# Normalised rows kept in DRAM between two phases, and masked copies of q made by ScalarE

**Profile.** How to read it: one execution, slowest core, us unless ns; L and a number is a source line. 1 busy time by engine, 2 the same in 40 slices (tenths; PEclk the granted TensorE clock), 3 DMA queues, 4 the chain that set the end, 5 groups by cost and what they waited for, 6 DMA issues and landing times.

```text
span 916.1 us, 22380 instructions
## 1 busy us (share of the span) xinstructions
PE 794.8 (87%) x8130; PEld 498.4 (54%) x8130; DVE 743.8 (81%) x2009; ACT 433.7 (47%) x929; POOL 522.4 (57%) x698
## 2 busy tenths in 40 slices
PE   3777888785989898989989998989898989989895
PEld 2656656573555465545555555555555645555553
DVE  1488888886698888888888898888888888888775
ACT  3388888833344343434443434444443434343441
POOL 4146676656366564657574655556565557574642
PEclk9799999995899997999999999999997999999998
DMA  9111122102000000000101000000000000000000
GB/s 271 37 32 52 48 58 56 51 24 58 1 13 25 13 25 13 25 12 25 32 6 36 12 25 13 25 12 25 13 25 12 25 13 25 20 17 25 2 13 12
DMA packets 31580, 28.10 MB, mean 31 GB/s; under 512 B 1360, under 2 KB 25968, under 8 KB 31472
## 3 DMA queue, kind: packets, MB, share of 16 engines
q1 hardware_dynamic: 29696, 20.98, 8.5%
q10 hardware_dynamic: 1776, 5.70, 2.0%
HBM read 18.29 MB, written 8.39 MB: 29 GB/s over the span
## 4 chain that ended last, share of the span: by engine, by line
PE 57%; POOL 13%; DVE 11%; issue 10%; ACT 8%; DMA 0%; POOLq 0%; DVEq 0%; ACTq 0%
PE bank L1211 11%; PE bank L1114 10%; POOL t L1450 6%; PE bank L1088 5%; PE bank L1159 5%; PE bank L1139 4%; PE bank L1153 4%; POOL pat L1419 3%; DVE acc L1664 3%; PE bank L1126 2%; DVE ms L1548 2%; PE bank L1169 2%; PE bank L1219 2%; ACT kTm L694 2%; DVE pT L853 2%
## 5 line engine op out<-in xcount | busy, mean ns | idle before, releaser
L1419 POOL TENSOR_SCALAR_AFFINE_SELECT pat<-pat 128x512 f32<-128x512 f32 x256 | 207.1, 834 | 206.1 <-ACT pat L1333 206.0
L1333 ACT ACTIVATE pat<-bank 128x512 f32<-128x512 f32 x256 | 138.8, 593 | 176.1 <-PE bank L1114 173.6
L1664 DVE SCALAR_TENSOR_TENSOR acc<-bank,w,acc 128x128 f32<-128x128 f32 x448 | 156.8, 350 | 24.6 <-PE bank L1211 10.9
L1211 PE MATMUL bank<-mexp,y1T 128*128 128x512 f32 x256 | 158.5, 704 | 8.3 <-DVE acc L1664 8.3
L1114 PE MATMUL bank<-qm,b_kT 32*32 32x512 f32 (+3 forms) x2048 | 145.5, 447 | 13.7 <-ACT pat L1333 12.0
L1211 PEld LDWEIGHTS bank<-mexp,y1T 128*128 128x128 f32 x256 | 43.3, 206 | 73.8 <-issue 32.9
L1351 ACT ACTIVATE zT<-bank 128x128 f32<-128x128 f32 x64 | 17.7, 277 | 131.3 <-PE bank L1159 131.3
L1153 PEld LDWEIGHTS bank<-fqT,state 128*128 128x128 f32 x480 | 64.2, 199 | 28.0 <-issue 27.9
L1159 PE MATMUL bank<-pat,vm 128*32 128x128 f32 x2048 | 70.0, 278 | 0.0
L1139 PEld LDWEIGHTS bank<-qkv,fk 128*128 128x128 f32 x480 | 61.5, 200 | 7.7 <-issue 7.7
L1139 PE MATMUL bank<-qkv,fk 128*128 128x128 f32 x480 | 64.2, 283 | 0.0
(11 more groups left out here) (152 smaller groups left out, 1594.5 us busy)
## 6 DMA issues: line engine op xcount, KB each, us to landing
xs<-x_dram SPq DMA_DIRECT2D x16, 256.0 KB
y_scratch<-y SPq DMA_DIRECT2D x16, 256.0 KB
b_xs<-x_dram SPq DMA_DIRECT2D x16, 256.0 KB, 3.2
b_y<-y_scratch SPq DMA_DIRECT2D x16, 256.0 KB, 2.8
out_dram<-outs SPq DMA_DIRECT2D x16, 256.0 KB, 2.4
w1T<-w1T_dram ACTq DMA_DIRECT2D x4, 512.0 KB, 11.7
w<-w_dram ACTq DMA_DIRECT2D x4, 512.0 KB, 13.2
pack_weights<-pack_weights_dram ACTq DMA_DIRECT2D x1, 634.0 KB, 7.8
```

Of the source, the lines that this page charges most:

```text
L1211: nc.tensor.matmul(to[:], y1T[b.parity][:, c * P:(c + 1) * P], mexp[:, half * 512:(half + 1) * 512], start=True, stop=True)\
L1333: nc.scalar.activation(pat[c % 2][:, g * GA:(g + 1) * GA, :].rearrange("p j q -> p (j q)"), S_BANKS[k][:], ACT.Square, scale=1.0 / DA).the ...
L1419: nc.gpsimd.affine_select(out=heads, in_=heads, compare_op=ALU.is_ge, fill=zero, base=0, pattern=[[0, GA], [1, P]], channel_multiplier=-1) ...
L1664: nc.vector.scalar_tensor_tensor(out=acc[e % 2][:, c, :], in0=src[:, k * D:(k + 1) * D], scalar=w[b.parity][:, c, e:e + 1], in1=prior, op0 ...
```

**Starting point.**

| quantity | value |
|---|---|
| median of 3 runs (lowest to highest) | 917.5 us (915.2 to 919.6) |
| profiled execution, its own time | 917.81 us |
| span of its profile | 916.1 us |
| TensorE matmul busy | 794.8 us, 87% |
| VectorE busy | 743.8 us, 81% |
| GpSimd busy | 522.4 us, 57% |
| ScalarE busy | 433.7 us, 47% |
| chain that ended last | TensorE 57%, GpSimd 13%, VectorE 11%, issue 10%, ScalarE 8% |
| mean granted TensorE clock | 0.931 of full speed |

**Computes.**

```python
xn  = layernorm(x)                       # 8192 rows of 128
# branch 1, over the 512 positions of each of the 16 sequences: 16 heads of 8
q, k, v = split(xn @ W + b)              # q, k: rmsnorm per head, then rotary embedding
z   = (square(q @ k.T / 8) * causal) @ v
a   = xn + z @ Wo.T
# branch 2: softmax attention along the first axis (16 long), 4 heads of 32, then experts
y1  = layernorm(xn + softmax_attention(xn)) * g1 + b1
out = x + a + layernorm(y1 + experts(y1)) * g2 + b2     # top 1 of 8 experts, with a capacity
```

**Patch.** The first phase stores its normalised rows to a second DRAM tensor, from two buffers in place of one; the second phase loads them (two buffers as well) and no longer computes statistics, inverse root and rows. ScalarE writes the four masked copies of q directly out of the PSUM bank, with the mask as its per-partition scale; the plain copy of q and VectorE's four products are gone.

```diff
+    t["xn"] = nc.dram_tensor("xn_scratch", (LB, NS, D), F32, kind="Internal").ap()
...
         for o in range(2, 6):
             soft.load(Batch(0, o))
+            soft.store_xn(Batch(0, o - 2))
         for i in range(NB // 2 - 3):
             for o in two:
                 soft.load(Batch(i, o + 6))
+                soft.store_xn(Batch(i, o + 4))
                 soft.store(Batch(i, o))
+        for o in range(NB - 2, NB):
+            soft.store_xn(Batch(0, o))
         for o in two:
             squared.load_x(Batch(0, o))
+        soft.all_xn_stored()
+        for o in two:
+            squared.load_xn(Batch(0, o))
...
                 squared.load_x(Batch(i, o + 2))
+                squared.load_xn(Batch(i, o + 2))
                 squared.load_y1(Batch(i, o + 2))
...
+    def store_xn(b):
+        sp.wait_ge(s["xn"].sem, s["xn"].by(b))
+        sp.dma_start(nv[b.number], xn[b.parity][:].rearrange("p t d -> p (t d)")).then_inc(xn_stored[b.parity], 16)
...
     def norm(b):
...
+        if b.number >= 2:
+            act.wait_ge(xn_stored[b.parity], 16 * (b.number // 2))
...
+    def load_xn(b):
+        if not (isinstance(b.i, int) and b.number < 2):
+            sp.wait_ge(s["xxn"].sem, s["xxn"].by(b.prev().prev()))
+            sp.wait_ge(s["xT"].sem, s["xT"].by(b.prev().prev()))
+        sp.dma_start(xn[b.parity][:], nv[b.number]).then_inc(xn_loaded[b.parity], 16)
...
     def pe_xT(b, turn):
-        pe.wait_ge(s["xn"].sem, s["xn"].by(b))
+        pe.wait_ge(xn_loaded[b.parity], 16 * (b.number // 2 + 1))
...
-    def act_qT(b, turn):
+    def act_qm(b, turn):
         act.wait_ge(passed, turn.full)
-        act.wait_ge(s["qm"].sem, s["qm"].by(b.prev()))
-        nc.scalar.activation(qT[:], turn.to[:], ACT.Copy).then_inc(s["qT"].sem, 1)
+        act.wait_ge(s["s_full"].sem, s["s_full"].by(b.prev().prev()))
+        for j in range(GA):
+            nc.scalar.activation(qm[b.parity][:, j, :], turn.to[:], ACT.Copy, scale=jmask[:, j:j + 1]).then_inc(s["qm"].sem, 1)
...
-    def pool_rstd(b):
...
-    def dve_stats(b):
...
-    def dve_xn(b):
...
-    def dve_qm(b):
-        dve.wait_ge(s["qT"].sem, s["qT"].by(b))
-        dve.wait_ge(s["pat"].sem, s["pat"].by(b.prev().prev()))
-        for j in range(GA):
-            nc.vector.tensor_scalar(qm[b.parity][:, j, :], qT[:], jmask[:, j:j + 1], None, ALU.mult).then_inc(s["qm"].sem, 1)
```

More of the change, by code:

```diff
@@ L108, in build @@
 def build(nc, t):
+    t = dict(t)
+    t["xn"] = nc.dram_tensor("xn_scratch", (LB, NS, D), F32, kind="Internal").ap()
     ctx = ExitStack()
@@ L278, in _ @@
         squared.act_double(b0)
-        squared.act_qT(b0, T("q'"))
+        squared.act_qm(b0, T("q'"))
         squared.act_kT(b0, T("k'"))
@@ L314, in _ @@
         s13, s14, s15, s16 = after_loop
-        squared.pool_rstd(b0)
         soft.pool_step(s13)
@@ L324, in _ @@
         squared.pool_res(b0)
-        squared.pool_rstd(Batch(0, 1))
         soft.front_free(pool)
@@ L334, in _ @@
         squared.pool_body(Batch(LASTB, -1), zero)
-        squared.pool_body(Batch(LASTB, 0), zero, more=1)
+        squared.pool_body(Batch(LASTB, 0), zero)
         last_b = Batch(LASTB, 1)
-        squared.pool_body(last_b, zero, more=0)
+        squared.pool_body(last_b, zero, more=False)
         squared.pool_rstd2(last_b)
@@ L358, in _ @@
         s13, s14, s15, s16 = after_loop
-        squared.dve_stats(b0)
         soft.dve_step(s13)
-        squared.dve_xn(b0)
         soft.dve_step(s14)
@@ L377, in _ @@
         squared.dve_rope(b0)
-        squared.dve_qm(b0)
-        squared.dve_stats(Batch(0, 1))
         soft.front_free(dve)
@@ L382, in _ @@
         squared.dve_fk(b0, 0)
-        squared.dve_xn(Batch(0, 1))
         squared.dve_fk(b0, 1)
@@ L393, in _ @@
         squared.dve_body(Batch(LASTB, -1), TURNS)
-        squared.dve_body(Batch(LASTB, 0), TURNS, more=1)
+        squared.dve_body(Batch(LASTB, 0), TURNS)
         last_b = Batch(LASTB, 1)
-        squared.dve_body(last_b, LAST, more=0)
+        squared.dve_body(last_b, LAST, more=False)
         squared.dve_ym(last_b, Turn(last_b, LAST, "bias"))
@@ L537, in softmax_attention @@
         m[k] for k in ("ident", "ipT", "opT", "bcol", "pbcol", "ln", "mhalf", "lneps", "blockmask"))
-    x, y1_dram = t["x"], t["y1"]
+    x, y1_dram, xn_dram = t["x"], t["y1"], t["xn"]
     sb, sem = m["sb"], m["sem"]
@@ L551, in softmax_attention @@
     nb = sb("nb", [P, TT])
-    xn = sb("xn", [P, TT, D])
+    xn = [sb(f"xn{i}", [P, TT, D]) for i in two]
     xT = [sb(f"xT{i}", [P, TT * P]) for i in two]
@@ L577, in softmax_attention @@
     stored = [Signal(sem(f"a_y1_stored{i}"), 0) for i in two]
+    xn_stored = [sem(f"a_xn_stored{i}") for i in two]
     zeroed = sig("a_zeroed")
@@ L586, in softmax_attention @@
     yv = y1_dram.rearrange("l (g n t) d -> g n l (t d)", t=TT, n=8)
+    nv = xn_dram.rearrange("l (g n t) d -> g n l (t d)", t=TT, n=8)
     B_XT, B_Q, B_K, B_V, B_S, B_O, B_Y = *bank[0:6], bank[6:8]
@@ L597, in load, with all_xn_stored @@
         sp.dma_start(xs[b.parity][:].rearrange("p t d -> p (t d)"), xv[b.number]).then_inc(x_loaded[b.parity].sem, 16)
+    def store_xn(b):
+        sp.wait_ge(s["xn"].sem, s["xn"].by(b))
+        sp.dma_start(nv[b.number], xn[b.parity][:].rearrange("p t d -> p (t d)")).then_inc(xn_stored[b.parity], 16)
+    def all_xn_stored():
+        for o in two:
+            sp.wait_ge(xn_stored[o], 16 * (NB // 2))
     def store(b):
@@ L612, in turn_x @@
         for c in range(TT):
-            last = nc.tensor.transpose(B_XT[:, c * P:(c + 1) * P], xn[:, c, :], ident[:])
+            last = nc.tensor.transpose(B_XT[:, c * P:(c + 1) * P], xn[b.parity][:, c, :], ident[:])
         last.then_inc(s["xT_full"].sem, 1)
@@ L713, in norm @@
         act.wait_ge(s["xT_full"].sem, s["xT_full"].by(b.prev()))
+        if b.number >= 2:
+            act.wait_ge(xn_stored[b.parity], 16 * (b.number // 2))
         for c in range(TT):
-            nc.scalar.activation(xn[:, c, :], xs[b.parity][:, c, :], ACT.Identity, bias=nb[:, c:c + 1],
+            nc.scalar.activation(xn[b.parity][:, c, :], xs[b.parity][:, c, :], ACT.Identity, bias=nb[:, c:c + 1],
                                  scale=rstd[:, c:c + 1]).then_inc(s["xn"].sem, 1)
@@ L902, in softmax_attention @@
     phase.store = store
+    phase.store_xn = store_xn
+    phase.all_xn_stored = all_xn_stored
     phase.all_stored = all_stored
@@ L939, in squared_attention_and_experts @@
     upper, ones, first, mhalf, lneps, eps, carry = (m[k] for k in ("upper", "ones", "first", "mhalf", "lneps", "eps", "carry"))
-    x, y1_dram, out = t["x"], t["y1"], t["out"]
+    x, xn_dram, y1_dram, out = t["x"], t["xn"], t["y1"], t["out"]
     H2 = 2 * HA
@@ L964, in squared_attention_and_experts @@
     qr = sb("qr", [P, TT, 2 * D])
-    qT = sb("b_qT", [P, TT * P])
     qm = [sb(f"qm{i}", [P, GA, TT * P]) for i in two]
@@ L971, in squared_attention_and_experts @@
     xs = [sb(f"b_xs{i}", [P, TT, D]) for i in two]
-    stats, mv, rstd = sb("b_stats", [P, TT, 6]), sb("b_mv", [P, TT, 2]), sb("b_rstd", [P, TT])
-    xn = sb("b_xn", [P, TT, D])
+    xn = [sb(f"b_xn{i}", [P, TT, D]) for i in two]
     res = [sb(f"res{i}", [P, TT, D]) for i in two]
@@ L997, in squared_attention_and_experts @@
     x_loaded = [sem(f"b_x_loaded{i}") for i in two]
+    xn_loaded = [sem(f"b_xn_loaded{i}") for i in two]
     y_loaded = [sem(f"b_y_loaded{i}") for i in two]
@@ L1004, in squared_attention_and_experts @@
     s = {n: Signal(sem("b_" + n), per) for n, per in dict(
-        stats=TT, mv=TT, veps=1, rstd=1, xn=TT, xxn=1, res=1, xT=1, qkv=TT, vm=TT, sq=1, ms=1, lnv=1, r0=1,
-        va=1, ra=1, rb=1, rc=1, rr=1, qn=1, t1=TT, t2=2, qr=1, qd=2, qT=1, qm=GA, kT=1,
+        xxn=1, res=1, xT=1, qkv=TT, vm=TT, sq=1, ms=1, lnv=1, r0=1,
+        va=1, ra=1, rb=1, rc=1, rr=1, qn=1, t1=TT, t2=2, qr=1, qd=2, qm=GA, kT=1,
         fk=TT - 1, fq=TT - 1, fqT=2 * (TT - 1), st_full=TT - 1, state=2 * (TT - 1),
@@ L1017, in squared_attention_and_experts @@
     LAST = [n for n in TURNS if "'" not in n]
-    MOVED = {"xT'": ("xT", 1, 1), "q'": ("qT", 1, 1), "k'": ("kT", 1, 1), "y1T'": ("y1T", 1, 1), "lg'": ("lg", 1, 1),
+    MOVED = {"xT'": ("xT", 1, 1), "q'": ("qm", GA, 1), "k'": ("kT", 1, 1), "y1T'": ("y1T", 1, 1), "lg'": ("lg", 1, 1),
              "rank'": ("carry", 1, 1), "wT": ("wT", 1, 0), "bias": ("ym", 1, 0), "out": ("zo", 1, 0)}
@@ L1050, in squared_attention_and_experts @@
     xv = x.rearrange("b (c p) d -> b p c d", p=P)
+    nv = xn_dram.rearrange("b (c p) d -> b p c d", p=P)
     yv = y1_dram.rearrange("b (c p) d -> b p c d", p=P)
@@ L1080, in pe_xT @@
         for c in range(TT):
-            last = nc.tensor.transpose(to[:, c * P:(c + 1) * P], xn[:, c, :], ident[:])
+            last = nc.tensor.transpose(to[:, c * P:(c + 1) * P], xn[b.parity][:, c, :], ident[:])
         last.then_inc(passed, 1)
@@ L1406, in act_body @@
             act_double(n)
-            act_qT(n, T("q'"))
+            act_qm(n, T("q'"))
```

(31 more changed lines are left out.)

**Forecast.** TensorE was taken to set the second phase's pace. A bank wait costing 2 to 4 us over 15 batches, against 3 to 5 us gained at the turn between the phases, gave about 916 us, between 908 and 922.

**Outcome.** About level: a run takes 0.5% more time than it did.

The changed kernel takes 924.67 us (median of 20 runs, 919.83 to 926.58) beside 918.31 us before (20 runs, 914.36 to 924.31). The ratio is 1.005 with a 95% interval of 1.0033 to 1.0067: about half a per cent slower; the medians lie 6.4 us apart. The profiled execution took 924.59 us, its span is 922.9 us, and its mean granted TensorE clock is 0.925, where it was 0.931.

What follows compares the result with a forecast made beforehand.

Steps and rivals of the forecast that it cites:

- no change that counts: Whole kernel: time within 0.5% of before, chance 0.50; faster by over 0.5% had 0.29, slower by over 0.5% had 0.21.
- VectorE's work is off the chain: Second phase: over 4 us of VectorE's work removed per batch shortens little, as VectorE then waits for TensorE instead.
- the copies end when y3b would start: Each batch: ScalarE's four q copies end near 524.2, y3b starts at 524.18; it waits 0.1-0.3 us, 2-4 us over 15 batches.
- 3 to 5 us come back at the turn between the phases: Turn between phases, where all engines wait in turn: VectorE loses over 4 us of work, gaining perhaps 3 to 5 us.
- the other side would be 924 us: Bank wait before y3b grows to 0.5 us a batch, nothing gained, about 924 us; slower by over 0.5% had 0.21.
- scaled copies that run longer: ScalarE's scaled q copies outlast the plain 0.58 us one: one of two ways to a 0.5 us bank wait, about 924 us.
- a turn that waits for the stored rows: Turn between phases waits for stored rows to come back: the other way to no gain, about 924 us.
- the 2.3 of the estimate: ScalarE's work on q in each batch: four copies, at 0.58 us for one, take about 2.3 us.
- The stored rows were forecast to cost nothing: Loads are issued a batch ahead in the second phase; extra stores have a whole step to land in the first.

**Why the prediction was wrong.**

Forecast were 916 us (908 to 922) and, as likeliest, no change that counts; measured were 924.67 us and a ratio of 1.005 (1.0033 to 1.0067), 6.4 us between the medians.

**Main cause.** The four masked copies read the PSUM bank of the transposed q one after the other, and the last expert product of the batch (y3b), which writes the same bank, waits for the fourth. In the profile of the changed kernel it starts 5.55 us after the rotation of q and k begins in 10 of 15 batches, and later only where the transposes of k end later. With TensorE's clock nearly levelled by two unused matmuls in its wait ahead of the transposes of q, the changed kernel takes 922.23 us, and the same kernel with the bank freed after one plain copy 907.13 us: the held bank is worth 15 us, 13 of them between runs with like mean clocks. Without the filler most of that hides behind the lower clock: the transposes of k ahead of that product then take up to 1.06 us in place of 0.63, so that it could not start much earlier anyway. What is left was measured with the four copies as the only change to the kernel before: 921.58 us beside 918.6, 3.0 us more (ratio 1.0027, 1.001 to 1.0044), about half of the 6.4 us. In executions with the same mean granted clock of 0.934 the changed kernel took 919.83 to 921.88 us (7 runs) and the kernel before 917.35 to 917.70 (3 runs): again some 3 us.

The other half goes with the clock, as far as the runs show. Of the 20 executions of the changed kernel 11 ran at a mean of 0.925 to 0.927 and took 924.15 to 926.58 us; of the 41 executions of the kernel before that were timed beside the experiments, only two ran below 0.928, at 0.924, and both took 925.38 us. At that end nothing is left of the difference. What makes the changed kernel run there more often was not found.

**That VectorE's work is off the chain: right within the batches.** It lost 61.5 us of busy time. Over the stretches where that work stood, from one gate transpose to the copy of the next y1, on to the rotation and on to the last expert product but one (y3a), the batches of both kernels take 14.68, 11.58 and 3.05 us.

**That the copies end when y3b would start, and delay it by 0.1 to 0.3 us a batch, 2 to 4 us in all: right in kind, and in size with some luck.** It is 0.32 us a batch and 4.8 us in all between the two profiles, and 3.0 us by the kernel with the copies alone. But the forecast read one batch, in which the product started 5.42 us after the rotation; in other batches of the kernel before it started at 4.70 to 5.46, and on the levelled clock the copies cost 0.97 us a batch. That the low clock hides two thirds of it was not counted on.

**That 3 to 5 us come back at the turn between the phases: wrong, and this is the step that failed.** It rested on VectorE having over 4 us less to do there. Nothing came back; the turn takes 0.76 us longer. In the kernel before, the chain of waits over 175 to 236 us reads:

```profile
212.95 2.29 DVE qr L1568
...
216.75 0.59 ACT b_qT L1317
...
217.76 1.28 DVE qm L1574 x3
219.04 0.09 issue
219.13 1.94 PE bank L1114 x10
```

and in the changed kernel:

```profile
219.70 0.58 ACT qm L1341
220.28 0.50 ACT b_kT L1346
220.78 0.24 issue
221.02 1.94 PE bank L1137 x10
```

VectorE's products did end the wait of the first scores there, as the forecast supposed, but the change moved that work and did not remove it. Before, VectorE made the products while ScalarE copied k; now ScalarE's four copies and its copy of k come one behind the other. The rotation began at 212.95 us before and at 214.08 after, so the scores start 6.18 us after it before and 6.94 after. The same 6.18 stand in the profiles with the products on VectorE (stored rows alone; the kernel before with the two unused matmuls), and the same 6.94 in those with four copies out of PSUM (copies alone; the changed kernel with the two unused matmuls). The statistics that VectorE no longer makes stood behind the products, off that chain. And the whole first phase, from its first output product of the attention to that rotation, takes 162.44 us before and 162.51 after, so neither the extra stores nor the saved work moved it. The other 1.1 of the 1.9 us by which the second phase began later lie ahead of that product (50.51 and 51.57 us). They need no effect of the change: in the kernel before with the two unused matmuls, which has the same instructions up to there, it comes at 54.48.

**That the other side would be 924 us: right in size, but not by what was named.** Feared were scaled copies that run longer, or a turn that waits for the stored rows. One scaled copy takes 680 ns in the records, the plain one 577, but they overlap, and four take 2.40 us, near the 2.3 of the estimate. The Trainium skill, page "ScalarE: Activation LUTs", section "What ACT_TABLE_LOAD costs", says that an operand taken from a per-partition pointer adds about 93 ns to an activation and that activations in a row overlap by about as much; the 103 ns more of one and the 0.57 us from one to the next, 0.11 us under the length of one, agree.

**What stays open.** The stored rows were forecast to cost nothing. With them alone the kernel took 922.43 us, 3.8 us more than before (ratio 1.0036, 1.002 to 1.0052). With them and the bank freed early it took 925.03, no better than with the bank held; 1.5 us of that is ScalarE's longer way to the first scores at the turn. The batches of both take as long as those of the kernel before, but their profiles hold three batches of 45.5 us, where that of the kernel before holds two, at 2.5 us each, and their median clocks are 0.929 and 0.925 (0.931 before). On the levelled clock the kernel before and the one with stored rows and early release take 906.98 and 907.13 us, the same within some 2 to 3 us. So the loss goes in good part with how often the clock is low. Not wholly, it seems: at mean clocks of 0.928 to 0.930 the kernel with stored rows alone took 922.26 us (median of 11 runs) and the kernel before 920.53 (5 runs on that chip), and no stretch of the trace shows the difference. What decides which batches get the low clock was not found, and that freeing the bank pays is shown only where the clock is levelled, or against a bank held longer still (945.18 us when the product waited for all five operations).

**What to carry to other kernels.**

Work taken from an engine that waits anyway is worth nothing; before a gain is counted, there must be a row in which that engine ends a wait. Where the work is moved and not removed, its new place has to be put into the same chain: here ScalarE's copies took longer to the first scores than the products that they replaced. Moving an operation to read PSUM directly also moves the moment at which the bank comes free, and with a fixed list of turns the next writer pays: ask who writes the bank next and when it could start at the full clock, or copy once and work from SBUF. And where TensorE's clock falls once per loop, small changes get lost in it or grown by it: level it before comparing.

**What the runs showed of the hardware.**

TensorE is at one of two levels, 2.4 and 1.2 GHz (1.0 and 0.5 in the records); in the profile of the kernel before it fell to the lower one for a few microseconds in 14 of 15 batches (mean 0.96 over most of them), after the wait of about 1.76 us for the rotation. Two unused matmuls in that wait took the kernel before from 919.04 to 906.98 us, ratio 0.9864 (0.9842 to 0.9887), and its mean clock from 0.931 to 0.953 or more, though TensorE had more to do. The Trainium skill, page "TensorE: Matmul & The Clock Gate", section "Part 1: The HAM clock gate", calls the throttled state the default, which activity releases; these runs agree. Of the slow stretch at a kernel's start it says that it differs from run to run and costs under 1% of a typical kernel; here the clock falls again in the batches, which is another case, and levelling most of that gave back 1.3%.

One kernel's executions differ with that clock: the changed one took 919.83 to 921.88 us at a mean of 0.934 and 924.15 to 926.58 us at 0.925 to 0.927, with the same instructions. The mean does not tell all: two executions at 0.930 took 920.05 and 924.90 us.
